# Holding the later loads back until both halves of the first weights have landed, and issuing them all from SyncE

**Profile.** One profiled execution on the slowest core, in us unless ns is written; L12 is line 12 of the kernel. 1 busy time (PEld: TensorE's weight loads), 2 busy tenths in 40 slices (PEclk: granted clock), 3 DMA queues, 4 the chain that ended last, 5 costly groups with the idle time before them and its releaser, 6 DMA issues.

```text
span 134.5 us, 2638 instructions; the slowest of 8 cores (127.8 to 134.5 us)
## 1 busy us (share of the span) xinstructions
PE 117.7 (88%) x1070; PEld 92.2 (69%) x1070; DVE 70.3 (52%) x186; ACT 52.7 (39%) x128; POOL 21.6 (16%) x35
## 2 busy tenths in 40 slices
PE   6739879999988998999899799779888899999991
PEld 3328766787766886757888478558455678888981
DVE  0431966265641823526979717824034286786741
ACT  0422949878887031022110134115911137652400
POOL 6210960000000000323329012420000200000000
PEclk9986999999999999999999999999999999888888
DMA  3982998300000000000000000000000000000001
GB/s 54 160 294 82 357 347 296 160 7 0 7 0 0 5 5 0 0 0 0 5 0 0 0 0 0 0 5 0 0 0 0 0 5 0 0 2 0 0 0 39
DMA packets 1485, 6.15 MB, mean 46 GB/s; under 512 B 185, under 2 KB 962, under 8 KB 1346
## 3 DMA queue, kind: packets, MB, share of 16 engines
q1 hardware_dynamic: 800, 5.12, 12.4%
q10 hardware_dynamic: 674, 0.88, 2.4%
HBM read 5.87 MB, written 0.13 MB: 45 GB/s over the span
## 4 chain that ended last, share of the span: by engine, by line
issue 42%; PE 23%; DVE 17%; POOL 6%; DMA 6%; ACT 3%; POOLq 1%; ACTq 0%; DVEq 0%
DMA w<-wpack_dram 6%; PE bank L1243 3%; PE bank L1244 3%; PE bank L1268 3%; PE bank L1270 3%; POOL qbd L365 2%; PE bank L1297 2%; DVE lg L778 2%; DVE prod L387 2%; DVE prod L376 2%; DVE at L801 2%; PE bank L962 2%; PE bank L1264 1%; POOL ht L620 1%; DVE sq L372 1%
## 5 line engine op out<-in xcount | busy, mean ns | idle before, releaser
L1297 PE MATMUL bank<-idle 128*128 128x128 f32 (+3 forms) x102 | 26.3, 387 | 4.3 <-POOL idle L550 1.3
L1297 PEld LDWEIGHTS bank<-idle 128*128 128x128 f32 x102 | 17.6, 205 | 11.8 <-issue 2.4
L731 DVE TENSOR_REDUCE nmx<-bank 128x2 f32<-128x512 f32 x16 | 10.3, 686 | 9.3 <-PE bank L1034 9.3
L457 ACT ACTIVATE pm<-bank,nmx 128x256 f32<-128x256 f32 x32 | 12.6, 487 | 1.6 <-DVE nmx L731 1.6
L1045 PE MATMUL bank<-w,pm 128*128 128x128 f32 x64 | 9.4, 282 | 1.8 <-ACT pm L457 1.4
L1026 PE MATMUL bank<-kT,qbd 64*64 64x256 f32 x128 | 9.6, 388 | 0.7 <-ACT kT L434 0.7
L463 ACT ACTIVATE pT<-bank 128x512 f32<-128x512 f32 x16 | 9.0, 596 | 2.8 <-PE bank L1045 2.4
L1045 PEld LDWEIGHTS bank<-w,pm 128*128 128x128 f32 x64 | 6.8, 141 | 3.5 <-ACT pm L457 3.1
L1243 PE MATMUL bank<-xfT,w 128*128 128x256 f32 x26 | 8.5, 411 | 0.1
L1244 PE MATMUL bank<-xfT,w 128*128 128x256 f32 x26 | 8.4, 406 | 0.0
L529 ACT ACTIVATE ha<-bank,w 128x256 f32<-128x256 f32 x13 | 5.9, 467 | 5.9 <-PE bank L1244 4.6
(11 more groups left out here) (234 smaller groups left out, 207.6 us busy)
## 6 DMA issues: line engine op xcount, KB each, us to landing
w<-wpack_dram SPq DMA_DIRECT2D x1, 3944.0 KB, 16.2
tv<-rel_v_rows_dram SPq DMA_DIRECT2D x1, 736.0 KB, 8.9
r<-rpack_dram ACTq DMA_DIRECT2D x1, 264.0 KB, 9.2
w<-wpack_dram ACTq DMA_DIRECT2D x1, 263.0 KB, 9.0
r<-rpack_dram ACTq DMA_DIRECT2D x1, 136.0 KB, 9.1
out_dram<-xo SPq DMA_DIRECT2D x2, 64.0 KB, 1.6
w<-wpack_dram SPq DMA_DIRECT2D x1, 127.0 KB, 4.3
w<-wpack_dram ACTq DMA_DIRECT2D x1, 127.0 KB, 7.7
```

The lines of the kernel that those rows point to most:

```text
L457: a = act.activation(pm[:, s % 2, c, j], score_banks[s % 2][c][:, j * S:(j + 1) * S], exp, bias=nmx[:, i:i + 1])
L731: v.tensor_reduce(nmx[:, i:i + 2], score_banks[n % 2][c][:].rearrange("p (j k) -> p j k", j=2), AX_X, ALU.max, negate=True).then_inc(max_r ...
L1297: mm(bank_[:, 0:cols], idle[:, 0:P], idle[:, 0:cols], start=True, stop=True)
```

**Old kernel.**

| | before |
|---|---|
| time, median of 3 | 135.21 us |
| time of the profiled execution | 136.4 us |
| its longest span (core 5) | 134.5 us |
| spans of its 8 cores | 127.8 to 134.5 us |
| TensorE busy, core 5 | 117.7 us (88%) |
| VectorE, ScalarE busy, core 5 | 70.3 us, 52.7 us |
| first weights, from issue to landing, core 5 | SyncE's half 4.3 us, ScalarE's half 7.7 us |
| second weights, first part of r, second part of r | 9.0 us, 9.1 us, 9.2 us |
| tv, last load | 8.9 us, 16.2 us |

**Reference program.**

```python
x = x + _L0_attn_ref(_layernorm(x), ...)   # 16 heads of 8, relative keys and values, softmax
x = x + _L0_ffn_ref(_layernorm(x), ...)    # attention among the heads of a token, gated mix of 8 experts
x = x + _L1_attn_ref(_layernorm(x), ...)   # linear attention, second-order Taylor features
x = x + _L1_ffn_ref(_layernorm(x), ...)    # 8 experts, top 2, and a shared one

def _L0_attn_ref(hidden_states, Wq, bq, Wk, bk, Wv, bv, Wo, bo, rel_k, rel_v):
    q = proj(Wq, bq); k = proj(Wk, bk); v = proj(Wv, bv)
    rk2, rv2 = rel_k[idx], rel_v[idx]       # idx = clip(key - query, -20, 20) + 20
    attn1 = jnp.einsum('bhqd,bhkd->bhqk', q, k)
    attn2 = jnp.einsum('bhqd,qkd->bhqk', q, rk2)
    attn = jax.nn.softmax((attn1 + attn2) / scale, axis=-1)
    w1 = jnp.einsum('bhqk,bhkd->bhqd', attn, v)
    w2 = jnp.einsum('bhqk,qkd->bhqd', attn, rv2)
    return (w1 + w2).transpose(0, 2, 1, 3).reshape(B, S, E) @ Wo.T + bo
```

**Modification.** Behind the first weights SyncE now waits until both halves have landed, and then issues the second weights, the first part of r, tv, the second part of r and b2, in this order; then come its waits and the last load, as before. ScalarE issues only its half of x and its half of the first weights.

```diff
             sp.dma_start(xin[:, 0], x_in[0, 0:P]).then_inc(x_loaded, 16)
             sp.dma_start(w[0:P // 2, 0:n1], wpack[0:P // 2, 0:n1]).then_inc(w_first_in, 16)
+
+            n0, r1 = W_AT["fWq"][0], R_AT["fbq"][0]
+            sp.wait_ge(w_first_in, 32)
+            sp.dma_start(w[:, n1:n0], wpack[:, n1:n0]).then_inc(w_in0, 16)
+            sp.dma_start(r[:, 0:r1], rpack[0:r1].partition_broadcast(P)).then_inc(r_in, 16)
             sp.dma_start(tv[:], bass.AP(rel_v_rows.tensor, 0, [[D0, P], [1, TV * D0]])).then_inc(tv_in, 16)
+            sp.dma_start(r[:, r1:], rpack[r1:].partition_broadcast(P)).then_inc(r_late_in, 16)
+            sp.dma_start(b2s[:], b2).then_inc(small_in, 16)
 
             sp.wait_ge(r_in, 16)
             sp.wait_ge(tv_in, 16)
-            n0 = W_AT["fWq"][0]
             sp.dma_start(w[:, n0:], wpack[:, n0:]).then_inc(w_in1, 16)
@@ block.scalar
-            n0 = W_AT["fWq"][0]
-            n1, r1 = W_AT["WvT"][0], R_AT["fbq"][0]
+            n1 = W_AT["WvT"][0]
             act.dma_start(xin[:, 1], x_in[0, P:2 * P]).then_inc(x_loaded, 16)
             act.dma_start(w[P // 2:P, 0:n1], wpack[P // 2:P, 0:n1]).then_inc(w_first_in, 16)
-            act.dma_start(r[:, 0:r1], rpack[0:r1].partition_broadcast(P)).then_inc(r_in, 16)
-            act.dma_start(w[:, n1:n0], wpack[:, n1:n0]).then_inc(w_in0, 16)
-            act.dma_start(r[:, r1:], rpack[r1:].partition_broadcast(P)).then_inc(r_late_in, 16)
-            act.dma_start(b2s[:], b2).then_inc(small_in, 16)
```

**Estimate beforehand.** The start was taken as bound by the late second half of the first weights. A slowest-core span of 129.5 us plus 1.9 us by which the profiled execution exceeds its longest span gave 131.4 us, range 129.4 to 134.0.

**After the run.** Run time went up by 6.7%.

The changed kernel took 143.79 us, the median of 6 runs (143.21 to 144.31). Beside it the kernel before took 133.64 to 135.51 us in three runs, whose median is the 135.21 us given as its time, and 142.76 to 145.66 us in three others; the median of all six is 139.13 us. The ratio is 1.067, 95% interval 1.054 to 1.080: slower.

The account below looks back on a forecast made before the run.

Parts of the forecast that it names:

- both halves of the first weights would land early: At the start: both halves land at about 4.5 us, instead of 7.7 us (ScalarE's) and 4.3 us (SyncE's).
- the normalised input would become the limit: TensorE's first transpose, at 8.96 us before and 3.2 us after the input was ready, would be limited by that input.
- the second weights would land near 9 us, in time: Issued at about 4.7 us instead of 2.5 us, taking 4.3 us; their use at 15.84 us comes some 4 us earlier.
- the span of a core that starts early and keeps its clock: Core 1 of the kernel before, transposes from 5.9 us: 127.8 us, against 133.1 us for late-starting core 0.
- The last load: The large expert load: predicted to begin near 11 us as before and to be needed much later.
- the span of the slowest core: Whole kernel on its slowest core: 129.5 us, taken between 127.8 us (core 1) and 133.0 us (core 4).
- 2.9 us of wait and 2.4 us of clock: What core 1's earlier start is worth over core 0: 2.9 us less wait, 2.4 us from clock and what follows.
- The rival that was named: Every core loses the clock late and the second weights land near 14 us, 2 us late: 136.9 us; slower overall 0.04.

**Why the prediction was wrong.**

**The main cause.** In the changed kernel TensorE's granted clock fell from 1.00 to 0.81 near 12 us, on both cores of a pair (0 and 1, 2 and 3, and so on) at once, and stayed down to the end. It fell right behind TensorE's first dense stretch, 16 matmuls of 128x256 with real data, which the change lets the two cores of a pair begin close together, at the full clock and some 8 us after the start. Within one execution of the changed kernel the cores that fell took 140.4 and 142.2 us, the six others 126.9 to 129.9 us. The time is that of the slowest core, and in each of the 11 runs of the changed kernel at least one pair fell: 143.79 us instead of some 132 us, the sum of 129.9 us and the 1.8 us by which the profiled execution (143.77 us) exceeded its longest span (142.0 us). The kernel before knew this early fall too (the clock of both cores of a pair at 0.87 or less on the average of the span), but on 16 of 128 pairs, in 12 of 32 executions; in the changed kernel it was 37 of 44 pairs. With zeros as moving data in those 16 matmuls, at the same times and durations, no core fell in four runs and the kernel took 130.75 us. The values behind them changed as well, and that was on a second chip, where the changed kernel ran with real data only behind two or five idle matmuls more (13 of 16 pairs fell early behind two).

**What held.** The prediction said that both halves of the first weights would land early and that the normalised input would become the limit: the first transpose began at 6.0 us on the slowest core, against 9.0 us before. It said that the second weights would land near 9 us, in time: issued at 5.69 us, they took 3.6 us, and were used at 11.40 us. It took 127.8 us as the span of a core that starts early and keeps its clock: 126.9 to 129.9 us on the six cores that kept it. The 130.75 us with zeros, where every core kept it, lies close to the 131.4 us forecast. The last load began at 13.7 us, not near 11 us, but no engine of the slowest core waited for it.

**The step that failed.** The term that failed is the span of the slowest core: 142.0 us was measured. The prediction took 129.5 us for it, between a core that kept its clock (127.8 us) and one that lost part of it late (133.0 us), as if a lost clock were the chance of single cores. The mean clock of that second core, core 4 of the kernel before, held two things: a stretch at 1.2 GHz near 84 to 90 us, and 0.81 from 114 us on, together with its neighbour, core 5. Two stages of core 4 (start and end, then busy times; the third number from the right is the granted clock):

```profile
86.00:90.00 4.00, 3.53 (x11) 2.78 (x12) 1.74 (x4) 0.77 (x2) 0.00 (x0) 0.50 0.00 0
...
115.00:120.00 5.00, 5.00 (x25) 4.40 (x24) 4.05 (x10) 2.79 (x7) 0.00 (x0) 0.81 0.01 2
```

The second was the one to ask about: what would make a pair fall to 0.81, and does the change bring it on earlier? In the kernel before, the halves took 4.3 and 7.7 us to land on the profiled core, and in no pair of its two profiled executions did both cores run the first dense stretch at the full clock and within 0.6 us of each other. That the late loads had kept most pairs apart or slow there is read from these eight pairs; no trace shows the kernel before in an execution with an early fall. The sum credited the removal of the late loads with 2.9 us of wait and 2.4 us of clock and did not ask what else they had done.

**The rival that was named.** It had the clock lost late on every core and the second weights late, 136.9 us. The clock was lost on most cores, but from 12 us on, and the weights were not late.

**What else was ruled out.** It is not the chip of the moment alone: on one chip, side by side, 16 of 20 pairs of the changed kernel fell early and 1 of 44 of the kernel before, which took 136.17 us where it was run again (143.86 us for the changed one). It does not need the wait: without it, with SyncE issuing all loads at once, the kernel took 144.56 us, though only 9 of 20 pairs fell. The new order of the loads is neither needed, as the kernel before can fall, nor enough: with five idle matmuls more ahead of the first transpose the changed kernel kept 1.00 through this stretch and took 136.54 us. And without the idle matmuls at the start, so that the stretch ran partly at 600 ns a matmul, no pair fell early and it took 133.98 us.

The Trainium skill, "TensorE: Matmul & The Clock Gate", section "Seeing it yourself", describes a peak-current limiter that takes a whole die to 13/16 of the clock once a third core of that die runs dense matmuls, depends on the data, and is not tripped by all-zero operands. The 0.81 (13/16 is 0.8125) and the run with zeros agree, though there the moving operand alone was zero. That a whole die falls does not: in one execution of the changed kernel cores 4 and 5 fell while 6 and 7 kept 1.00, so here it was a pair. The limiter as the cause behind the 0.81 is the account of the Trainium skill; the runs show the level, the pairs and the data.

**What stays open.** Why the stretch is spared when it begins at 11.3 us or later behind five idle matmuls, but not at 8.9 to 10.2 us behind two, was not settled: the place in time, the length of the idle stretch and the loads then in flight changed together. Nor was it tried to move the two cores of a pair apart at an otherwise equal start, so it is not shown that their nearness in time is part of the cause: 12 of 12 profiled pairs that ran the stretch at the full clock within 0.6 us of each other, by 10.2 us, fell, but without added idle matmuls only two pairs at the full clock were further apart, and those kept 1.00.

**What to carry to other kernels.**

Before crediting an earlier start, ask which engine now does its densest work on all cores at once, and look in the trace for any core whose granted clock stands between its two usual levels: it tells what the chip may do to all of them. For a metric of the slowest core one fallen pair is enough: here its fall cost about 12 us, against the 5.3 us by which an early core led a late one in the kernel before (127.8 and 133.1 us). Where a change at the start moves TensorE's busy time and leaves the other engines' alone, read the clock by stage before any wait.

**What the runs showed of the hardware.**

- A granted clock of 0.81 that belongs to pairs of cores: both fell within about 0.2 us of each other, and a pair of the same die could stay at 1.00 (140.4 and 142.2 us against 129.7 and 128.0 us).
- A fall near 12 us held to the end, interrupted only by stretches at 0.50, and cost about 12 us of a span of 128 us.
- With zeros as moving data in 16 matmuls of 379 ns each it did not come on any of 16 pairs, at the same durations and places; with real data it came on 37 of 44.
- The same fall can come late, during the dense expert matmuls: at 112 us on two pairs of the unchanged kernel, 135.0 and 136.1 us for cores 0 and 1 (whose transposes also began 2.5 to 2.8 us later) against 128.2 us for core 4, which did not fall.
- Until the first record of a core's clock in the trace the granted clock reads 1.00 even where matmuls show otherwise (634 ns instead of 379 ns in the run without idle matmuls at the start): there, the matmul's own duration is the row to read.
